# Instruction orders by readiness in a three-layer attention kernel, and its last layer finished in column halves

**Profile.** The page is one execution under the profiler, slowest core; times in us unless marked ns, Lnnn a source line. Parts: engine busy times, 40 slices in busy tenths (PEclk is TensorE's granted clock), DMA queues, the critical chain, the costliest instruction groups (busy, mean ns, idle before and its releaser), DMA issues.

```text
span 367.8 us, 6414 instructions
## 1 busy us (share of the span) xinstructions
PE 350.3 (95%) x2370; PEld 302.1 (82%) x2370; DVE 207.0 (56%) x525; ACT 130.4 (35%) x272; POOL 93.1 (25%) x80
## 2 busy tenths in 40 slices
PE   8999999999999999999999999799999999689995
PEld 6899988999989989989989989688776968335583
DVE  4864564546446355454555554245847958875446
ACT  3331215443233232423324355633236325434300
POOL 1454710460500502302302655720000002231000
PEclk9999999999999999999999999999999999989999
DMA  7998438744854154244335559759369100700001
GB/s 250 380 271 200 128 102 206 215 127 114 298 157 108 47 171 117 47 136 119 91 110 159 175 177 291 292 246 324 130 230 396 62 2 2 287 0 2 0 0 57
DMA packets 29336, 57.24 MB, mean 156 GB/s; under 512 B 9600, under 2 KB 13312, under 8 KB 28032
## 3 DMA queue, kind: packets, MB, share of 16 engines
q1 hardware_dynamic: 26768, 54.67, 47.1%
q10 hardware_dynamic: 2544, 2.25, 2.1%
HBM read 37.11 MB, written 4.06 MB: 112 GB/s over the span
## 4 chain that ended last, share of the span: by engine, by line
PE 81%; DVE 8%; DMA 4%; ACT 2%; issue 2%; POOL 1%; SPq 0%; ACTq 0%; DVEq 0%; POOLq 0%
PE ps L1160 53%; PE ps L1286 6%; PE ps L1448 4%; PE ps L1306 3%; DMA kt<-kst 2%; DMA klat<-klst 2%; PE ps L1216 2%; PE ps L1357 2%; PE ps L1430 2%; PE ps L1288 1%; PE ps L1375 1%; PE ps L1414 1%; PE ps L1415 1%; ACT pr L647 1%; DVE kst L839 1%
## 5 line engine op out<-in xcount | busy, mean ns | idle before, releaser
L466 POOL TENSOR_TENSOR hl<-raw,hh 128x512 fp32r<-128x512 f32 x24 | 31.8, 1343 | 112.5 <-DVE hh L827 112.5
L647 ACT ACTIVATE pr<-ps,small 128x544 f32<-128x544 f32 x32 | 22.9, 715 | 81.2 <-PE ps L1307 81.2
L922 DVE RECIPROCAL small<-small 128x1 f32<-128x1 f32 x32 | 5.3, 164 | 73.1 <-ACT pr L647 73.1
L1160 PE MATMUL ps<-wvh,hh 128*128 128x384 f32 x128 | 44.8, 350 | 0.2 <-ACT v L608 0.2
L1160 PE MATMUL ps<-wvl,hh 128*128 128x384 f32 x128 | 43.2, 337 | 0.0
L1160 PE MATMUL ps<-wvh,hl 128*128 128x384 f32 x128 | 43.0, 336 | 0.0
L1160 PE MATMUL ps<-hh,wkh 128*128 128x512 f32 x84 | 34.1, 406 | 0.3 <-DVE hl L883 0.3
L1286 PE MATMUL ps<-pt,v 128*96 128x128 f32 x256 | 33.2, 273 | 0.0
L916 DVE TENSOR_REDUCE small<-ps 128x1 f32<-128x544 f32 x32 | 23.2, 725 | 17.5 <-PE ps L1160 16.5
L1160 PE MATMUL ps<-hl,wkh 128*128 128x512 f32 x84 | 33.0, 392 | 0.0
L1160 PE MATMUL ps<-hh,wkl 128*128 128x512 f32 x84 | 32.8, 391 | 0.0
(11 more groups left out here) (204 smaller groups left out, 790.4 us busy)
## 6 DMA issues: line engine op xcount, KB each, us to landing
wo<-in_wob SPq DMA_DIRECT2D x4, 2048.0 KB, 8.2
raw<-in_ctxT SPq DMA_DIRECT2D x28, 256.0 KB, 4.2
kt<-kst SPq DMA_DIRECT2D x16, 384.0 KB, 3.7
kt<-kst SPq DMA_DIRECT2D x16, 256.0 KB, 3.8
wq<-in_wqT SPq DMA_DIRECT2D x3, 1024.0 KB, 14.6
woxr<-in_woxT SPq DMA_DIRECT2D x3, 1024.0 KB, 7.1
wqb<-in_wqbn SPq DMA_DIRECT2D x1, 3072.0 KB, 11.0
kt<-kst SPq DMA_DIRECT2D x16, 128.0 KB, 3.6
```

The costliest lines, as they stand in the source:

```text
L466: pool.tensor_tensor(hl[par][:, k, :], raw[:, k, :], hh[par][:, k, :], ALU.subtract).then_inc(s_ctx_low, 1)
L647: act.activation(pr[:].rearrange("p (a k) -> p a k", a=2), ps[:, sbank(g):sbank(g) + 2, 0:HALF], ACT.Exp, bias=nm[:, g:g + 1], accum_out=r ...
L1160: mm = pe.matmul(o, w, m, start=first and i == 0, stop=last and i == 2)
```

**Old kernel.**

| | before |
|---|---|
| time, median of 3 (lowest, highest) | 371.0 us (368.2, 371.15) |
| the profiled execution's own time | 369.61 us |
| its span | 367.8 us |
| granted TensorE clock, mean | 0.995 |
| PE busy | 350.3 us (95%), 2370 matmuls |
| VectorE, ScalarE, GpSimd busy | 207.0, 130.4, 93.1 us |
| share of TensorE on the chain that ended last | 81% |

**Computes.**

```python
# x (8, 32, 512), ctx (8, 512, 512); layernorm has no weights
h = layernorm(x)
q = (h @ Wq.T)                      # 16 heads of 96
k, v = (cat([ctx, h]) @ Wk.T), (cat([ctx, h]) @ Wv.T)   # 4 key/value heads of 96
x = x + softmax(q k^T / sqrt(96)) v @ Wo.T

h = layernorm(x)
ql = rms_norm(h @ wq_a.T)           # 192
kv = h @ wkv_a.T                    # 64 latents, 64 rotary
# q = ql @ wq_b.T: 32 heads of 128 + 64 (rotary); keys and values from rms_norm(kv[:64]) @ wkv_b.T
x = x + causal_softmax((q_nope k_nope + q_rope k_rope) / sqrt(192)) v @ wo.T

x = x + layernorm(x) @ ffn_weight.T + ffn_bias
```

**Patch.** The steps of each engine are put in other orders, and the waits and PSUM banks that hang on them are fitted.

- Batch loop: TensorE issues all of its projection steps of a group, then the scores, where the scores stood between the two halves; in the last two batches the same is done with the output products. VectorE's low parts of the keys and queries come ahead of the row maxima.
- End of the first layer: the key transfers of the last batch come ahead of the load of the last third of the output weights; ScalarE's and GpSimd's splits of that third come behind the split of the attention output. VectorE places and splits the last group ahead of the second layer's first normalisation.
- Second layer: combines are spread among the queries; pairs 6, 7, 9 and later use the two banks of the latent scores, pair 8 one of the first two; more products come ahead of `combine(12)`.
- Last layer: for the second tile the bias is added by GpSimd, the final fused pass is made in two column halves, and the second half is stored from ScalarE's queue.

```diff
@@ -291,7 +291,13 @@
-            return B_PAIR + p % 2 if p < HP else B_LAT + p % 2
+            if p < 6 or p == 8:
+                return B_PAIR + p % 2
+            return B_LAT + (p + (p > 8)) % 2
+
+        def pbank(t):
+
+            return B_PAIR + 1 - t
@@ -339,9 +345,9 @@
-            def keys(b, par, first=0, last=NK):
-
-                for j in range(first, last):
+            def keys(b, par):
+
+                for j in range(NK):
                     sp.wait_ge(s_k_out, NK * b + j + 1)
@@ -416,11 +422,10 @@
                     out_weights(1)
-                    keys(B - 1, par, 0, 2)
+                    keys(B - 1, par)
                     sp.wait_ge(s_q_low, B)
...
                     rope_save(2)
-                    keys(B - 1, par, 2, NK)
                 if left(b) == 1:
@@ -453,10 +458,11 @@
             sp.dma_start(wf16[:], A["wfT"]).then_inc(s_wf, 16)
-            for t in range(TT):
-                sp.wait_ge(s_residual, 2 * TT + t + 1)
-                sp.dma_start(out[P * t:P * t + P, :], xs[:, t, :]).then_inc(s_out, 16)
-            sp.wait_ge(s_out, 16 * TT)
+            sp.wait_ge(s_residual, 2 * TT + 1)
+            sp.dma_start(out[0:P, :], xs[:, 0, :]).then_inc(s_out, 16)
+            sp.wait_ge(s_residual, 2 * TT + 2)
+            sp.dma_start(out[P:TOK, 0:D // 2], xs[:, 1, 0:D // 2]).then_inc(s_out, 16)
+            sp.wait_ge(s_out, 16 * 3)
@@ -521,10 +527,10 @@
             each_batch(pool, beside)
-            wox_low(0, 10)
+            wox_low(0, 8)
             half_low(0)
             half_low(1)
-            wox_low(10, 12)
+            wox_low(8, 12)
@@ -547,6 +553,9 @@
             norm(3)
+            pool.wait_ge(s_const, 16 * 7)
+            pool.wait_ge(s_xn, 3 * TT)
+            pool.tensor_tensor(xs[:, 1, :], xs[:, 1, :], bias[:], ALU.add).then_inc(s_biased, 1)
@@ -665,8 +674,8 @@
                         wox_high(0, 2)
-                    if left(b) == 1 and g < 2:
-                        wox_high(4 * (g + 1), 4 * (g + 1) + 2)
+                    if left(b) == 1 and g == 0:
+                        wox_high(4, 6)
@@ -687,7 +696,7 @@
                     if left(b) == 1 and g == 2:
-                        wox_high(10, 12)
+                        wox_high(8, 12)
@@ -767,22 +776,28 @@
             key_out()
-            for q in range(2, 5):
-                query_lat(q)
-            for p in range(EARLY):
-                combined_high(p)
+            query_lat(2)
+            query_lat(3)
+            combined_high(0)
+            query_lat(4)
+            combined_high(1)
+            combined_high(2)
+            combined_high(3)
             query_lat(5)
             latent_exps(0)
+            query_lat(6)
             latent_exps(1)
-            query_lat(6)
             query_lat(7)
-            combined_high(EARLY)
+            combined_high(4)
+            combined_high(5)
             weighted_high(0)
-            for p in range(EARLY + 1, 9):
-                combined_high(p)
+            combined_high(6)
+            combined_high(7)
+            combined_high(8)
             latent_exps(2)
+            combined_high(9)
             latent_exps(3)
-            for p in range(9, 13):
+            for p in range(10, 13):
                 combined_high(p)
@@ -790,6 +805,8 @@
                 turn_out(2, B_PROJ, x3h, t, t + 1)
+            act.wait_ge(s_residual, 2 * TT + 3)
+            act.dma_start(out[P:TOK, D // 2:D], xs[:, 1, D // 2:D]).then_inc(s_out, 16)
@@ -959,14 +976,12 @@
                         high(b + 2, par, 2 * g + 1)
+                    if ahead and g >= 2:
+                        k_low(b + 2, par, g - 2)
                     if ahead and g == KV - 1:
-                        k_low(b + 2, par, 1)
+                        query_low(b + 2, par)
                     if more or g + 2 < KV:
                         largest_negated(n + 2, (g + 2) % KV)
-                    if ahead and g == 2:
-                        k_low(b + 2, par, 0)
-                    if ahead and g == KV - 1:
-                        query_low(b + 2, par)
                     if last and g >= 1:
@@ -983,20 +998,29 @@
                 batch(b, b % 2)
+            o_out(B - 1, KV - 1)
+            o_split(KV - 1)
             dve.wait_ge(s_rope_saved, 96)
             normalise(2, 0, 1)
-            o_out(B - 1, KV - 1)
-            o_split(KV - 1)
             residual(1)
...
-                bank = B_S if m % 2 == 0 else B_PAIR
-                r = slice(8 * m, 8 * m + 8)
-                dve.wait_ge(s_absorbed_high, 2 * m + 2)
+                absorbed_low_first(m)
+                absorbed_low_rest(m)
+
+            def absorbed_low_first(m):
+
+                bank, r = B_S if m % 2 == 0 else B_PAIR, slice(8 * m, 8 * m + 8)
+                dve.wait_ge(s_absorbed_high, 2 * m + 1)
                 dve.tensor_tensor(wal[:, r, :], ps[:, bank, :].rearrange("p (h c) -> p h c", h=8),
                                   wah[:, r, :], ALU.subtract).then_inc(s_absorbed_low, 1)
+
+            def absorbed_low_rest(m):
+
+                bank, r = B_S if m % 2 == 0 else B_PAIR, slice(8 * m, 8 * m + 8)
+                dve.wait_ge(s_absorbed_high, 2 * m + 2)
                 dve.tensor_tensor(was[QB:P, r, :], ps[0:QB, bank + 1, :].rearrange("p (h c) -> p h c", h=8),
@@ -1023,7 +1047,9 @@
                     absorbed_low(0)
-                    absorbed_low(1)
+                    absorbed_low_first(1)
+                else:
+                    absorbed_low_rest(1)
             dve.wait_ge(s_latT_high, 2)
@@ -1097,38 +1123,41 @@
             dve.stream_shuffle(kpT[:, 2], kpT[:, 1], PARTNER).then_inc(s_key_partner, 1)
-            for q in range(2, 5):
-                rope(q)
+            rope(2)
+            rope(3)
+            rope(4)
+            combined_low(0)
+            combined_low(1)
             mask(0)
             mask(1)
-            for p in range(EARLY):
-                combined_low(p)
+            combined_low(2)
+            combined_low(3)
             rope(5)
...
             rope(6)
+            rope(7)
             total(0)
             total(1)
-            rope(7)
+            combined_low(4)
             back(0)
             back(1)
-            combined_low(EARLY)
             mask(2)
             mask(3)
+            combined_low(5)
             weighted_low(0)
-            combined_low(5)
+            combined_low(6)
+            combined_low(7)
             largest(2)
-            combined_low(6)
+            combined_low(8)
             largest(3)
-            combined_low(7)
-            combined_low(8)
             combined_low(9)
...
             combined_low(10)
+            combined_low(11)
             back(2)
             back(3)
-            combined_low(11)
             combined_low(12)
@@ -1137,7 +1166,7 @@
                 dve.wait_ge(s_product, TT + t + 1)
-                dve.tensor_tensor(xs[:, t, :], xs[:, t, :], ps[:, B_PAIR + t, :], ALU.add).then_inc(s_residual, 1)
+                dve.tensor_tensor(xs[:, t, :], xs[:, t, :], ps[:, pbank(t), :], ALU.add).then_inc(s_residual, 1)
                 dve.wait_ge(s_residual, TT + t + 1)
@@ -1145,11 +1174,20 @@
                 turn_low(2, B_PROJ, x3h, x3l, t, t + 1)
-                link(dve.tensor_tensor(xs[:, t, :], xs[:, t, :], bias[:], ALU.add))
-            for t in range(TT):
-                dve.wait_ge(s_product, 2 * TT + t + 1)
-                dve.scalar_tensor_tensor(out=xs[:, t, :], in0=ps[:, B_S + t, :], scalar=rr[:, t:t + 1],
-                                         in1=xs[:, t, :], op0=ALU.mult, op1=ALU.add).then_inc(s_residual, 1)
+                if t == 0:
+                    link(dve.tensor_tensor(xs[:, t, :], xs[:, t, :], bias[:], ALU.add))
+
+            def finish(t, c):
+
+                dve.scalar_tensor_tensor(out=xs[:, t, c], in0=ps[:, B_S + t, c], scalar=rr[:, t:t + 1],
+                                         in1=xs[:, t, c], op0=ALU.mult, op1=ALU.add).then_inc(s_residual, 1)
+
+            dve.wait_ge(s_product, 2 * TT + 1)
+            finish(0, slice(0, D))
+            dve.wait_ge(s_product, 2 * TT + 2)
+            dve.wait_ge(s_biased, 1)
+            finish(1, slice(0, D // 2))
+            finish(1, slice(D // 2, D))
@@ -1312,23 +1350,25 @@
                         at = NK * KC + 2 * KC * g
-                        project(b + 1, 1 - par, at, at + KC)
-                        scores(b, par, g + 2)
-                        project(b + 1, 1 - par, at + KC, at + 2 * KC)
+                        if ahead:
+                            project(b + 1, 1 - par, at, at + 2 * KC)
+                            scores(b, par, g + 2)
+                        else:
+                            project(b + 1, 1 - par, at, at + KC)
+                            scores(b, par, g + 2)
+                            project(b + 1, 1 - par, at + KC, at + 2 * KC)
                     elif g >= 2 and ahead:
                         at = NK * KC // 2 * (g - 2)
```

(63 more changed lines are left out.)

**Effect.** Change in run time: -2.5%.

| | before | after |
|---|---|---|
| time, median (lowest, highest) | 370.01 us (368.2, 371.15), 4 runs | 360.56 us (359.76, 360.69), 4 runs |
| ratio | | 0.9745 (95%: 0.9695 to 0.9794) |
| the profiled execution's own time, its span | 369.61 us, 367.8 us | 360.69 us, 358.8 us |
| PE busy | 350.3 us | 347.5 us |
| PE idle in the span | 17.5 us | 11.3 us |

The account below looks back on a forecast made before the run. TensorE was taken to bound the kernel, so only its 17.5 us of idle time could be had. Gains summed to 6.5 us, less about 1 us for new waits; forecast 365.0 us, range 361.5 to 369.5.

Parts of the forecast that it names:

- the waits at the combined weights: Second layer: two other PSUM banks for pairs 6 and 7 and three combines to do there give back 2.8 of 3.4 us.
- the end of the first layer: Attention output's low part gives back 1.5 of 1.5 us, products ahead of last scores 0.8 of 1.5, last group 0.8 of 1.0.
- the query turns: Second layer: both query turns ahead of absorb give back 0.6 of the 0.9 us wait for the turned queries.
- new waits: Waits that the refilled order itself brings, anywhere in the kernel: about 1 us lost.
- What bounds the kernel: Whole kernel: TensorE, busy 350.3 of 367.8 us with unchanged matmuls, so only its 17.5 us of idle time can be given back.
- The discount: End of the first layer: only 0.8 of 1.5 us counted for products ahead of last scores, 0.8 of 1.0 for the output group.
- The batch loop: TensorE hardly waits there and the later scores still leave a whole step for their softmax: zero.
- the way to the slower side: Scores behind 8 projection steps delay softmax in some 30 steps, 0.2 us each; with new waits 373 us; slower 0.04.
- The last layer: Last fused pass about 0.9 us as halves for 0.75, smaller last store, moved bias add done before the last product: zero.

**Why the forecast had the side right and the size wrong.**

**What failed.** The forecast said 365.0 us (361.5 to 369.5), and the kernel took 360.56 us. Two terms of its sum were too small: 2.8 us for the waits at the combined weights, where 5.3 us came, and 3.1 us for the end of the first layer, where 5.6 us came. A third, 0.6 us gained by the query turns, came out as 1.6 us lost, because a low part that the change put off made TensorE wait 2.2 us; the forecast had 1 us for all new waits. The terms also don't add up to what was forecast: 371.0 - 6.5 + 1 is 365.5 us, and no term stands for the other 0.5 us.

**The main cause.** TensorE does the same 2370 matmuls, and the new orders give back time in which it stood idle or ran at the low clock, in two stages of the profiled execution: 6.1 us in the batches and the end of the first layer (214.42 to 208.31 us), and 5.9 us in the stage of queries, combined weights and products (73.78 to 67.85 us). With the end of the first layer alone put back the first of these stages was 5.56 us longer and the kernel took 366.63 us; with the second layer's orders and banks alone put back the second was 5.36 us longer and the kernel took 365.79 us, where the changed kernel took 360.56 us. Against that stand 1.6 us lost between them, in the stage of the absorbed weights, and 0.2 us in the last layer.

**What bounds the kernel: right but for the busy time.** It was forecast that TensorE bounds the kernel and that only its idle time, 17.5 us, could be had. 6.2 us of it were: 11.3 us are left. The busy time fell as well, from 350.3 to 347.5 us, with the same matmuls. The forecast had put that at nothing, and it has two sources.

- A wait costs more than its row. In the kernel before, the scores that wait 0.73 us start 1.11 us after the start of the two matmuls ahead of them; without a wait, what follows the same two matmuls starts after 0.14 us:

```profile
241.71 0.38 PE L1288 MATMUL ps<-pt,v 128*96 128x128 f32 x2
241.85 0.47 PE L1160 MATMUL ps<-woxh,oh 128*128 128x512 f32 x1
...
251.63 0.38 PE L1288 MATMUL ps<-pt,v 128*96 128x128 f32 x2
252.74 1.02 PE L1160 MATMUL ps<-kt,qc 96*128 96x272 f32 x6 [0.73 <-DVE pt L950]
```

  So a wait listed with 0.7 us takes 0.97 us, since the last matmuls ahead of it still count as busy while they run out. With TensorE's order in the last two batches put back, two such waits, 1.5 us in the list, lengthened the stage by 2.02 us. The Trainium skill, "Perfetto Trace Analysis", section "Per-instruction lifecycle: what the profiler-reported window actually captures", says that for TensorE the reported end is computed from the size of the instruction. No run here shows how the end is made. In the trace the recorded end of these two matmuls, where nothing waits, lies 0.24 us behind the start of the next one.
- The clock. Behind waits of 2.0 and 0.86 us the kernel before ran two combines at half the granted clock (1.2 for 2.4 GHz), 3.6 us. With matmuls that nobody reads put into those waits, the clock stayed at 0.999 or more in all ten runs and the stage was 0.66 us shorter; the median, 368.31 us for 368.94 us, does not differ beyond noise. TensorE's busy time in the stage is 69.22 us in the kernel before, and 67.80 us with the old orders at the full clock.

**The combined weights: right in kind, short in size (2.8 us forecast, 5.3 us measured, the clock's 0.66 us apart).** A combine multiplies the weights of one pair of heads in one bank, and TensorE may reuse the bank when VectorE has taken the low part out. It was forecast that the double buffer of two PSUM banks, emptied by VectorE behind 2.48 us of other low parts, held TensorE, and that three combines in other banks would cover this. They do, but for 0.5 us ahead of the first product. The trace corrects two things. Pairs 5 and 6 held the two banks, not 4 and 5; and of the waits at this point only that of 2.0 us, at the combine of pair 7, was for a full bank. Pairs 8 and 9 go to two other banks, and their combines wait for the low parts of pairs 6 and 7 because the old code asks for it at every pair. And the row of 3.4 us was too small a measure. With the old orders put back into the changed kernel the clock stayed full in this stage and the same waits were 4.3 us, because in the kernel before two combines at half clock covered a wait of 0.86 us that would else have stood there. A further 1.15 us stood ahead of the second latent scores under "issue": VectorE's last rotary product ended at 314.32 us, and the scores started at 314.42 us:

```profile
313.64 0.68 DVE L1055 TENSOR_TENSOR qsn<-ps,ropeq 128x512 f32<-128x512 f32 x1
314.42 0.67 PE L1430 MATMUL ps<-qlat,kpT 64*32 64x256 f32 x16 [1.15 <-issue]
```

In the new order that product comes ahead of the softmax sums, and the gap is gone. The forecast left this row out; it names no engine. Listed, these waits are 4.3 + 1.1 us with the old orders and 0.7 us with the new ones, and the stage is 5.36 us longer.

**The end of the first layer: right in kind, taken at half (3.1 us forecast, 5.6 us measured).** It was forecast that ScalarE's wait for the key transfers no longer delays the split of the attention output, that output products fill the time ahead of the last scores, and that the last group comes ahead of the normalisation. All three waits went, whole or down to 0.2 us, and the forecast had counted 1.5 of 1.5, 0.8 of 1.5 and 0.8 of 1.0 us. A fourth went with them, 0.7 us for ScalarE's copy of the transposed probabilities: ScalarE had stood 3.8 us behind the transfers and made this copy late:

```profile
231.59 1.14 ACT L584 CAST woxh<-woxr 128x512 fp32r<-128x512 f32 x2 [3.79 <-DMA kt<-kst]
232.63 0.58 ACT L673 COPY pt<-ps 128x512 f32<-128x512 f32 x1
```

The discount had no row behind it. The work to fill the waits was there in full, two output products, six matmuls that take 1.4 us (248.84 to 250.21 us in the kernel before), for a wait of 0.7 us. With TensorE's order in the last two batches alone put back, the stage was 2.02 us longer and the kernel took 362.02 us. How the other 3.5 us divide among the key transfers, the splits, the normalisation and TensorE's last output products was not tested.

**The query turns: wrong in sign (0.6 us gained forecast, 1.6 us lost).** It was forecast that both turns of the queries ahead of the transposes of the absorbed weights would save part of a wait of 0.9 us. That wait is gone, but a new one of 0.4 us stands ahead of the turns once the cause of the loss is taken away, and what is left is 0.3 us. The loss has another cause: the change also moved one low part of the second group behind the second tile's normalisation, and the fourth raw product of these weights waits for that low part. The timeline of TensorE in the changed kernel:

```profile
277.69 1.52 PE L1396 MATMUL ps<-wqb,wkn 128*64 128x192 f32 x16 [2.22 <-DVE was L1024]
```

The forecast did not ask who waits for the deferred part. With it alone put back, the stage took 15.30 instead of 17.22 us (15.60 us in the kernel before) and the kernel 357.3 us, the fastest of all. The clock can fall behind this wait too: in three of the four other profiled kernels that have it the stage took 18.4 us at a granted clock of 0.91.

**The batch loop: nearly right (zero forecast, 0.7 us gained).** With the old order of the loop and the old last layer put back the batches took 0.70 us longer, of which 0.4 us is one wait in the list. The kernel's time did not show it (360.49 for 360.56 us). Scores issued behind all projections never held the softmax: in the changed kernel's list of waits only 0.2 us behind a low part of the keys is new in this stage. So the way to the slower side, 0.2 us in each of 30 steps, did not happen.

**The last layer: nearly right (zero forecast, 0.2 us lost).** The halves and the second queue gave nothing that can be seen: from the start of the last four matmuls to the end of the span it is 4.30 us, and 4.33 us in the kernel before. GpSimd's bias add cost something; the forecast had counted it as moved away at no price. VectorE and GpSimd in the changed kernel:

```profile
351.98 1.16 POOL L558 TENSOR_TENSOR xs<-xs,bias 128x512 f32<-128x512 f32 x1 [25.82 <-DVE xn L1173]
352.16 0.16 DVE L824 RECIPROCAL small<-small 128x1 f32<-128x1 f32 x1 [0.27 <-ACT small L577]
352.36 0.79 DVE L825 TENSOR_TENSOR small<-small 128x1 f32<-128x1 f32 x1
353.18 0.16 DVE L826 TENSOR_TENSOR small<-small 128x1 f32<-128x1 f32 x1
...
353.21 1.20 PE L1593 MATMUL ps<-wf,x3h 128*128 128x512 f32 x4 [0.68 <-ACT x3h L611]
...
354.50 1.20 PE L1593 MATMUL ps<-wf,x3l 128*128 128x512 f32 x4
```

A product of one column takes 0.79 instead of 0.16 us and ends as GpSimd's add ends. All five profiled kernels with this add show 0.79 us, and the three without it 0.16 us. The low part behind it comes late: the last matmuls start 1.29 us after those of the high part (354.50 and 353.21 us), where the kernel before has 1.04 us (363.47 and 362.43 us). With the last layer (and the batch loop) as before, this stage took 9.05 us for 9.23 us. The Trainium skill, "GPSIMD Engine Reference", section "Specifications", says that GpSimd shares its SBUF interfaces with VectorE, with contention for VectorE instructions that have two SBUF inputs. The trace agrees: the slow one has two such inputs, and the reciprocal ahead of it, with one, took 0.16 us beside the same add.

**New waits: too small (1 us forecast, 2.9 us measured), and in other places.** They are 2.2 us for the deferred low part, 0.5 us ahead of the first product and 0.2 us for a low part of the keys, and all of them are inside the figures of the stages above.

**The whole.** Together, the forecast's terms for what is gained summed to 6.5 us, less 1 us for new waits, and the stages gave 6.1 + 5.9 - 1.6 - 0.2 = 10.2 us, less 1.2 us of chance in the first stage. The start was off as well: the forecast began at 371.0 us, the median of three runs, and the kernel before had 370.01 us with a fourth, 368.94 us in 19 later runs and 369.75 us in 7 more.

**What to carry to other kernels.**

On an engine that is busy 95% of the span, take every wait that a new order fills at its whole listed size and more: here 1.5 us in the list were 2.0 us in the stage, since work that runs out ahead of a wait counts as busy. Discount a term only where a row shows that the filling work is missing. Beside what a reordering brings forward, follow each thing that it puts off to whoever waits for it: one low part put off by a few instructions cost 1.9 us, about as much as the whole reordering of TensorE in the last two batches brought.

**What the runs showed of the hardware.**

- A stretch of half the granted clock followed a single wait of 2.2 us (for `was`), and in the kernel before waits of 2.0 and 0.86 us with one combine between them, on a TensorE that was busy on both sides. It did not do so every time: the wait for `was` was followed by it in three of the five profiled kernels that have it, and waits of 1.99, 0.86 and 0.86 us at the old combines in one of those kernels were not.
- What a low clock costs depends on what TensorE would have done: 3.6 us at half clock cost 0.66 us where VectorE set the pace, and a low stretch cost 1.2 us in the stage of the absorbed weights (18.42 for 17.22 us), where TensorE was busy all through it.
- A tensor product of one column on VectorE took 0.79 instead of 0.16 us beside a GpSimd add of 128x512, in five kernels of five.
